# A state-space layer with experts: scan in two channel halves, C products on GpSimd, B products on ScalarE, convolution out of PSUM

### What does this kernel compute?

```python
xn = layernorm(x)
# state-space branch: 512 inner channels, 16 states, 4 taps
xc, z = split((xn @ fc1_w.T + fc1_b) @ in_proj_w.T)
u  = silu(causal_conv4(xc, conv_w) + conv_b)
dt_low, Bm, Cm = split(u @ x_proj_w.T, [16, 32])
dt = softplus(dt_low @ dt_proj_w.T + dt_proj_b)
A  = -exp(A_log)
for t in time:                       # h: channels x states
    h   = exp(dt[t] * A) * h + (dt[t] * u[t]) * Bm[t]
    y[t] = sum_over_states(h * Cm[t])
y   = (y + u * D) * silu(z)
ssm = (y @ out_proj_w.T) @ fc2_w.T + fc2_b
# expert branch: top 2 of 8 experts, gates renormalised
moe = sum_over_top2(gate * (xn @ We[e] + be[e]))
out = x + ssm + moe
```

### What was edited?

The scan goes through the channels in two halves: 16 states of the first two channel blocks, then 16 of the other two. All products with B are on ScalarE, in pieces of 256 columns. All products with C are on GpSimd, one of 128 x 512 for each step; TensorE turns each of them five to seven steps later into two accumulating banks, which ScalarE empties once for each half. The convolution is one ScalarE pass from PSUM and three VectorE taps from PSUM, with the chunk's edge added on GpSimd. All expert adds are on VectorE, into an accumulator preloaded with the residual. The dt projection uses split fp32r operands, and softplus takes its first exponential straight from PSUM. Turned x has three PSUM banks, and all jobs share three others by a fixed table; expert, z and xc jobs run in one piece.

```diff
+TURN_LAG = (7, 7, 6, 6) + (5,) * 28
+X_BANKS, JOB_BANKS = 3, 3
+PROD_SLOTS = 6
+H_SLOTS = 4
+Q_XC = ((5,), (8,), (13,), (17,))
+Q_Z = ((15,), (19,), (21,), (23,))
+Q_MOE = ((2,), (4,), (6,), (7,), (18,), (25,), (38,), (40,), (42,), (50,), (51,), (53,), (58,), (59,), (60,), (62,))
+Q_SILU = 27
...
-        xb = sb("xb", [P, 2, TB, DI])
+        xb = sb("xb", [P, 2, TB, HD])
-        h = sb("h", [P, 2, DT, CT])
+        h = sb("h", [P, H_SLOTS, HK, CT])
-        prod = sb("prod", [P, 2, DT // 2, CT - C0])
+        prod = sb("prod", [P, PROD_SLOTS, CT])
-        ps_x = [psum(f"ps_x{i}") for i in range(2)]
-        ps_h = psum("ps_h")
-        ps_a = [psum(f"ps_a{i}") for i in range(ZB)]
-        ps_f = [psum(f"ps_f{i}") for i in range(FRONT_BANKS)]
-        ps_s = [psum(f"ps_s{i}") for i in range(SIDE_BANKS)]
+        ps_x = [psum(f"ps_x{i}") for i in range(X_BANKS)]
+        ps_a = [psum(f"ps_a{i}") for i in range(ACC_BANKS)]
+        ps_j = [psum(f"ps_j{i}") for i in range(JOB_BANKS)]
...
+            def multiply_c(ck, i):
+                m, kk = i // HK, i % HK
+                pool.wait_ge(scan_done, ck.count(STEPS, i + 1))
+                if kk == 0:
+                    pool.wait_ge(c_loaded[m % 4], ck.count(4 * UNITS, 16 * (m // 4 + 1)))
+                wait(pool, prod_turned, ck.count(STEPS, unit_before(PROD_SLOT, i) + 1))
+                pool.tensor_tensor(prod[:, PROD_SLOT[i], :], h[:, m % H_SLOTS, kk, :], c_wide[:, m % 4, :],
+                                   ALU.mult).then_inc(prod_ready, 1)
...
+            def scale_b(ck, m, t):
+                half, n = m // NSTATE, m % NSTATE
...
+                if t == 0:
+                    wait(act, x_filled, ck.count(STEPS, HK * (m - 1)))
+                act.activation(xb[:, m % 2, t, :], duT[:, t, half * HD:(half + 1) * HD], ACT.Identity,
+                               scale=bc[:, ck.part, t, n:n + 1]).then_inc(xb_ready, 1)
...
+            def tap(f, k, i):
+                bank = bank_of((XC, k))
+                w, back = HIST - 1 - i, i + 1
...
+                dve.scalar_tensor_tensor(u[:, f.part, k, back:CT], bank[:, 0:CT - back], cw[:, k, w:w + 1],
+                                         u[:, f.part, k, back:CT], ALU.mult, ALU.add).then_inc(conv_chain, 1)
...
             def turn_x(ck, q):
+                m, kk = q // HK, q % HK
+                if kk == 0:
+                    pe.wait_ge(xb_ready, ck.count(TB * UNITS, TB * (m + 1)))
+                wait(pe, scan_done, ck.count(STEPS, unit_before(X_SLOT, q) + 1))
                 for t in range(TB):
+                    last = pe.transpose(ps_x[X_SLOT[q]][:, t * P:(t + 1) * P], xb[:, m % 2, t, kk * P:(kk + 1) * P], ident[:])
                 last.then_inc(x_filled, 1)
-            def turn_h(ck, n, t):
...
+            def turn_prod(ck, i):
+                half, at = i // (STEPS // 2), i % (STEPS // 2)
+                pe.wait_ge(prod_ready, ck.count(STEPS, i + 1))
...
+                for t in range(TB):
+                    col = t % 2 * HD + i % HK * P
+                    last = pe.matmul(ps_a[t // 2][:, col:col + P], prod[:, PROD_SLOT[i], t * P:(t + 1) * P], ident[:],
+                                     start=at == 0 and t % 2 == 0, stop=at == STEPS // 2 - 1 and t % 2 == 1,
+                                     is_transpose=True, skip_group_check=True)
+                last.then_inc(prod_turned, 1)
...
                 for q in range(STEPS):
                     if has_steps:
                         turn_x(ck, q)
+                    for i in range(STEPS):
+                        at = i + TURN_LAG[i % (STEPS // 2)]
+                        if at == q and has_steps:
+                            turn_prod(ck, i)
+                        if at == q + STEPS and follows(ck, has_back, has_steps):
+                            turn_prod(b, i)
```

More of the change, by code:

```diff
@@ L26 @@
 BIG = 3.0e38
-EXP_CAP = 40.0
 EXP_AND_LN = 6
 RATIO = 2
[L32 to L65, removed]
+LN_CAP = 2.0 ** 60
@@ L66 @@
+Q_ACC = (38, 6)
+Q_GATE_Y = (4, 5, 12, 13)
+Q_EDGE = (8, 9, 10, 11, 12)
+Q_EDGE_ADD = 22
+Q_SILU = 27
+Q_TOP2 = tuple(range(37, 50))
+Q_E2 = 52
+Q_SHARE = (53, 54, 55, 56, 57, 58)
+Q_STATS = (39, 40, 41, 42)
+Q_AGGR = 47
 Q_NORM = 52
-Q_XB0 = 60
+Q_LOAD_X, Q_STORE_C, Q_LOAD_RES = 6, 38, 53
 XNT, LOGIT, LOGIT_TURN, XC, XDBL, BC, DELTA, DUT = "xnT", "logit", "logit_turn", "xc", "xd", "bc", "dt", "duT"
 GT, YG, OUT, Z, MOE = "gT", "yg", "out", "z", "moe"
[L73 to L78, removed]
@@ L95 @@
 SIDE_AT = {job: i for i, job in enumerate(SIDE)}
+BANK = {**numbered(XNT, (0, 1)), (LOGIT, 0): 0, (LOGIT_TURN, 0): 0, **numbered(XC, (0, 1, 0, 2)),
+        (XDBL, 0): 2, (BC, 0): 2, **numbered(DELTA, (0, 1, 0, 2)), **numbered(DUT, (0, 1, 0, 2)),
+        (GT, 0): 2, **numbered(YG, (0, 1, 2, 0)), **numbered(OUT, (1, 1, 2, 2)), **numbered(Z, (1, 1, 0, 1)),
+        **numbered(MOE, (2, 2, 1, 2, 0, 2, 0, 1, 1, 2, 1, 1, 0, 2, 1, 1))}
+BANK_JOBS = [sorted((job for job in PLACES if BANK[job] == bank), key=lambda job: PLACES[job][0])
+             for bank in range(JOB_BANKS)]
+assert all(PLACES[job][-1] < PLACES[later][0] for jobs in BANK_JOBS for job, later in zip(jobs, jobs[1:]))
 class Chunk:
@@ L245, in mamba_moe_kernel @@
         prep_split = sem("prep_split")
-        x_loaded = [sem(f"x_loaded{i}") for i in range(RATIO)]
+        bias_set = sem("bias_set")
+        x_loaded = sem("x_loaded")
+        res_loaded = [sem(f"res_loaded{i}") for i in range(RATIO)]
         out_stored = [sem(f"out_stored{t}") for t in range(4)]
@@ L315, in turn_xd, with turn_xbc @@
         def turn_xd(pe, bank):
+            for i, g in product(range(DT), range(3)):
+                at = i * XR + g * 32
+                last = pe.transpose(bank[:, at:at + 32], s_xp[0:32, i * P:(i + 1) * P], ident[0:32, 0:32])
+            return last
+        def turn_xbc(pe, bank):
             for i in range(DT):
-                last = pe.transpose(bank[:, i * XD:(i + 1) * XD], s_xp[:, i * P:(i + 1) * P], ident[0:XD, 0:XD])
+                last = pe.transpose(bank[:, i * 32:(i + 1) * 32], s_xp[BC0:BC0 + 32, i * P:(i + 1) * P],
+                                    ident[BC0:BC0 + 32, BC0:BC0 + 32])
             return last
@@ L321, in turn_dt @@
             for i in range(DT):
-                last = pe.transpose(bank[0:R, i * P:(i + 1) * P], s_dt[:, i, :], ident[:])
+                last = pe.transpose(bank[0:XR, i * P:(i + 1) * P], s_dt[:, i, :], ident[:])
             return last
@@ L361, in mamba_moe_kernel, with moe_added_at, front_count, bank_of @@
         N_LN = 2 * TB
[L362 to L378, removed]
+        N_ADD = 2 * len(Q_MOE)
+        N_CONV = DT * HIST
+        N_EDGE = len(Q_EDGE) + 1
         N_NORM = 4 + TB
         N_GATE = len(Q_TOP2) + len(Q_SHARE)
+        def moe_added_at(ck, i, j):
+            return moe_added, ck.count(N_ADD, 2 * i + j + 1)
         def side_count(ck, job):
[L384 to L393, removed]
+            filled = len([other for other in SIDE[:SIDE_AT[job] + 1] if side_ran(ck, other)])
+            return filled if ck.is_int() and ck.index == 0 else ck.count(NS, filled - NB)
+        def front_count(f, job):
+            return f.count(NF, FRONT_AT[job] + 1)
+        def bank_of(job):
+            return ps_j[BANK[job]]
         def front_taken(f, job):
@@ L433, in side_ran, with bank_before, unit_before @@
             return 0 < c.index <= CHUNKS if job in BACK_PLACES else 0 <= c.index < CHUNKS
+        def bank_before(ck, job):
+            users = BANK_JOBS[BANK[job]]
+            for back in range(1, 2 * len(users) + 1):
+                at = users.index(job) - back
+                c, other = ck.step(at // len(users)), users[at % len(users)]
+                if front_ran(c) if other in FRONT_PLACES else side_ran(c, other):
+                    return front_taken(c.step(1), other) if other in FRONT_PLACES else side_taken(c, other)
+            return None
+        def unit_before(slots, i):
+            at = i - 1
+            while slots[at % STEPS] != slots[i]:
+                at -= 1
+            return at
+        PROD_SLOT = [i % PROD_SLOTS for i in range(STEPS)]
+        X_SLOT = [q % X_BANKS for q in range(STEPS - 1)] + [1]
         def slot_before(ck):
@@ new lines, in steps @@
+            def steps(ck, has_back=True, has_front=True, has_norm=True, has_steps=True):
+                f, b, g = ck.step(1), ck.step(-1), ck.step(2)
+                for q in range(STEPS):
+                    if has_norm and q == Q_LOAD_X:
+                        load_x(g)
+                    if has_back:
+                        for t in range(TB):
+                            if q == Q_OUT[t][-1] + 2:
+                                store(b, t)
+                    if has_front and q == Q_STORE_C:
+                        store_c(f)
+                    if has_front and q == Q_LOAD_RES:
+                        load_residual(f)
+                    if q % 2 == 1:
+                        m = (q + 5) // 2
```

(118 more changed lines are left out.)

688 lines of the change are left out of this document (271 added, 417 removed).

### What does the profiler show before the change?

How to read it: one execution, slowest core, us unless ns; L and a number is a source line. 1 busy time by engine, 2 the same in 40 slices (tenths; PEclk the granted TensorE clock), 3 DMA queues, 4 the chain that set the end, 5 groups by cost and what they waited for, 6 DMA issues and landing times.

```text
span 4569.6 us, 93122 instructions
## 1 busy us (share of the span) xinstructions
PE 4006.9 (88%) x24732; PEld 3104.5 (68%) x24732; DVE 4026.3 (88%) x5415; ACT 3248.6 (71%) x5110; POOL 3376.1 (74%) x3986
## 2 busy tenths in 40 slices
PE   4888888989899888898888988888898989888888
PEld 2667666766676676666666766766676767667667
DVE  2799988899988898898989889998899998989998
ACT  3776777767777677777777776677776777766775
POOL 2778777777777787777877777876777777778775
PEclk7999999999999999999999999999999999999999
DMA  1000000000000000000000000000000000000000
GB/s 53 19 20 27 21 26 24 27 23 22 25 25 27 20 27 21 26 25 27 22 23 24 25 27 20 27 22 25 24 27 23 22 25 25 27 21 26 23 21 22
DMA packets 82126, 112.49 MB, mean 25 GB/s; under 512 B 11577, under 2 KB 48450, under 8 KB 81522
## 3 DMA queue, kind: packets, MB, share of 16 engines
q1 hardware_dynamic: 81522, 105.62, 7.6%
HBM read 88.29 MB, written 17.30 MB: 23 GB/s over the span
## 4 chain that ended last, share of the span: by engine, by line
PE 55%; DVE 21%; issue 16%; ACT 4%; DVEq 2%; POOL 0%; SPq 0%; DMA 0%; ACTq 0%; POOLq 0%
PE ps_s L1125 21%; PE ps_x L1233 12%; DVE h L1050 10%; PE ps_f L1125 7%; PE ps_h L1243 6%; PE ps_a L1254 5%; DVE yT L1066 4%; DVE acc L1036 2%; ACT dA L850 2%; PE ps_f L1183 1%; DVE dt L1003 1%; ACT L739 1%; DVE xnT L984 1%; DVE xc L995 1%; DVE wide L1015 1%
## 5 line engine op out<-in xcount | busy, mean ns | idle before, releaser
L1050 DVE TENSOR_TENSOR_SCAN h<-dA,state,ps_x 128x512 f32<-128x512 f32 x2048 | 2597.5, 1271 | 441.3 <-PE ps_x L1233 315.2
L662 POOL TENSOR_TENSOR prod<-h,c_wide 128x512 f32<-128x512 f32 x1024 | 1314.6, 1284 | 574.1 <-DVE h L1050 526.0
L850 ACT ACTIVATE dA<-dt,A 128x512 f32<-128x512 f32 x2048 | 1424.6, 713 | 17.3 <-DVE h L1050 15.4
L1233 PE MATMUL ps_x<-ident,xb 128*128 128x128 f32 x8192 | 1257.0, 276 | 133.3 <-DVE h L1050 111.2
L1233 PEld LDWEIGHTS ps_x<-ident,xb 128*128 128x128 f32 x8192 | 1000.9, 142 | 427.1 <-DVE h L1050 196.5
L1125 PE MATMUL ps_s<-w_exp,xnT 128*128 128x512 f32 x3072 | 975.7, 426 | 79.8 <-DVE acc L1036 61.5
L833 ACT ACTIVATE xb<-duT,bc 128x512 f32<-128x512 f32 x1024 | 728.7, 715 | 401.7 <-PE ps_x L1233 379.6
L651 POOL TENSOR_SCALAR xb<-duT,bc 128x512 f32<-128x512 f32 x1024 | 702.1, 693 | 214.1 <-PE ps_x L1233 184.8
L1243 PE MATMUL ps_h<-ident,h 128*128 128x128 f32 x4096 | 642.5, 280 | 178.6 <-DVE h L1050 165.1
L1125 PEld LDWEIGHTS ps_s<-w_exp,xnT 128*128 128x128 f32 x3072 | 499.9, 189 | 328.1 <-issue 170.8
L1066 DVE SCALAR_TENSOR_TENSOR yT<-ps_h,bc,yT 128x512 f32<-128x512 f32 x960 | 694.3, 723 | 0.8 <-PE ps_h L1243 0.8
(11 more groups left out here) (123 smaller groups left out, 4155.3 us busy)
## 6 DMA issues: line engine op xcount, KB each, us to landing
c_wide<-c_rows SPq DMA_DIRECT2D x256, 256.0 KB, 3.2
xin<-in_L_attn_x_dram SPq DMA_DIRECT2D x32, 512.0 KB, 3.9
out_dram<-acc SPq DMA_DIRECT2D x128, 128.0 KB, 1.7
xb<-in_L_attn_in_proj_w_dram SPq DMA_DIRECT2D x1, 1024.0 KB
yT<-in_L_ffn_We_dram SPq DMA_DIRECT2D x1, 1024.0 KB
u<-in_L_ffn_We_dram SPq DMA_DIRECT2D x1, 1024.0 KB
xb<-in_L_attn_fc_w_dram SPq DMA_DIRECT2D x2, 256.0 KB
xb<-n_L_attn_out_proj_w_dram SPq DMA_DIRECT2D x1, 512.0 KB
```

What stands on the lines that cost most here:

```text
L662: pool.tensor_tensor(prod[:, half, :, :], h[:, n % 2, ks, C0:CT], c_wide[:, n // CB % 2, n % CB:n % CB + 1, :].to_broadcast([P, DT // 2, C ...
L850: act.activation(dA[:, k, :], dt[:, ck.part, k, :], ACT.Exp, scale=A[:, k, n:n + 1]).then_inc(dA_ready, 1)
L1050: dve.tensor_tensor_scan(h[:, n % 2, k, :], dA[:, k, :], ps_x[q % 2][:], state[:, slot_before(ck), n, k:k + 1], ALU.mult, ALU.add).then_in ...
L1233: last = pe.transpose(ps_x[q % 2][:, t * P:(t + 1) * P], xb[:, n % 2, t, k * P:(k + 1) * P], ident[:])
```

### How long did it take before?

| what | before |
|---|---|
| time, median of 3 runs | 4584.21 us (4581.3 to 4586.48) |
| the profiled execution's own time, and its span | 4571.59 us, 4569.6 us |
| instructions | 93122 |
| granted TensorE clock | 0.985 of full |
| VectorE: first y products, history copies ahead of the convolution | 46.5 us, 64.0 + 56.6 us |
| VectorE: expert adds (672 + 96) | 310.9 + 45.3 us |
| ScalarE: taps, D products, first exponential of dt | 272.2, 92.2, 79.8 us |
| ScalarE: 128 table loads of 1283 ns | 82.1 + 41.1 + 41.1 us |
| GpSimd: B products, convolution adds and first taps | 702.1, 490.7, 98.8 us |
| GpSimd: expert adds | 163.8 + 23.5 us |
| TensorE: dt projection, 256 records | 145.3 us |

### What was predicted before the run?

The prediction took the kernel before to be bound by VectorE and TensorE together, both busy 88% of the span; after the change, 3920 us of TensorE work plus 460 us idle gave 4380 us, range 4230 to 4560.

### Did it help?

The edit hardly moved the run time (+0.27%).

The changed kernel took 4597.51 us (median of 20 runs, 4583.78 to 4604.9), the kernel before 4584.48 us beside it: a ratio of 1.0027 with a 95% interval of 1.002 to 1.0035. Differences in us are between the medians of two kernels, and can be some 5 us off: the 133 us further down are 128 us by the ratios.

The account below looks back on a forecast made before the run.

Parts of the forecast that it names:

- The work of the engines: Busy times after the change: TensorE about 3920 us, ScalarE about 3850, VectorE about 3560, GpSimd near 3300.
- The terms that I named: ScalarE: products from 729 to 1925 us, 646 us leave; GpSimd: 702 + 491 + 99 and 187 us swapped for 1024 C products.
- the some 90 us that I had taken off: TensorE sheds some 90 us in the dt projection and turns as many blocks as before.
- the 470 ns of the nearest row: ScalarE's 4096 B products of 256 columns cost 470 ns each, 1925 us in all.
- The waits that should go: TensorE's 165 us at the turns of h should go, and part of its 111 us at the turns of x.
- with 460 us idle left: TensorE's idle time falls from 563 to 460 us beside 3920 us of work, giving 4380 us.
- The slower side that I named: TensorE and ScalarE, coupled through the shorter xb buffer, wait for each other's long steps: 750 us idle, 4670 us; slower 0.16.

### Why was the prediction wrong?

**The main cause of the outcome.** A time of 4380 us was forecast, 204 us below the kernel before, and 4597.5 us was measured. The change does take work away, but it lets GpSimd's list and VectorE's list cross. At step 46 GpSimd must wait until VectorE has added the last output tile of the previous chunk behind scan 49, because its dt times u product overwrites what that output job reads. GpSimd stands still for 4.0 us in 30 of the 32 chunks (120 us in the trace), and everything behind it in its list with it: the clamp for which ScalarE's Ln waits, and behind the Ln the decays that VectorE scans with. With this wait taken away (the output jobs read weights in place of y, with every job at its step and the same list of work), the kernel took 4464.5 us instead of 4597.5 us, 0.9748 of the kernel before instead of 1.0027. With the clamps on GpSimd gone as well it took 4406.5 us, 0.9615. So 133 us hung on that wait. Whether the other 58 us hung on the 79 us of GpSimd's work in the clamps or on the shorter chain from Exp to Ln, no run separates.

**The work of the engines: right within 4%, for TensorE by luck.** I expected 3920 us of TensorE, 3850 of ScalarE, 3560 of VectorE and 3300 of GpSimd; measured were 3905, 3709, 3671 and 3221 us. The terms that I named add up to 3799 us for ScalarE and 3212 us for GpSimd, so I had put 50 and 90 us on top without a reason. On VectorE the times of the groups fell by 453 us together, where I had forecast 466, but records that had overlapped others went with them, and the busy time fell by only 355 us. TensorE's 3905 us hide a lower clock: worked out from the granted clock in the traces, it ran at 0.50 for 445 us, 379 of them busy, against 138 and 98 us in the old kernel. If work at 0.50 takes twice as long, an estimated 189 us of its busy time are the clock's, against 49 us before; without them its work fell from 3958 to 3716 us, by far more than the some 90 us that I had taken off. The B products of 256 columns lasted 498 ns, not the 470 ns of the nearest row, but the records of one engine overlap, so that 4096 of them kept it busy for 1840 us, 449 ns each. The Trainium skill says in "ScalarE: Activation LUTs", section "What ACT_TABLE_LOAD costs", that an activation with one pointer operand takes about 280 ns and 0.833 ns for each column, which is an estimated 493 ns here, and that successive ones overlap by some 93 ns; the trace agrees in both, with 498 ns for one product and 0.89 us for two in a row.

**The waits that should go: right.** TensorE's 165 us ahead of the turns of h are gone with those turns, and its 111 us for scans ahead of the turns of x fell to 4 us with the third bank. Of what took their place I had named only one in words, the turns of x, which now wait 161 us for ScalarE's products; the expert jobs wait 243 us.

**The step that failed: "with 460 us idle left".** TensorE was idle for 697 us (span 4602.8 less 3905.4 busy), 604.5 us with the stop taken away, and 561 us with the clamps gone too. I read TensorE's idle time from the waits of the old kernel, took off what the change removes, and put a round sum for what it adds. The stop that it adds can't be read from the old trace, but it could be read from the diff: the last output job in steps 47 and 48 with its add at 49, the first dt times u product at 40 + 6 = 46, and a wait of the latter for all output adds. In the old kernel the output jobs ended at step 24, and its first dt times u product stood at step 50. The Trainium skill says in "TensorE: Matmul & The Clock Gate", section "Architectural detail: the array is 16× 32×32, not 1× 128×128", that ScalarE and VectorE take their instructions strictly first in, first out, and so does each of GpSimd's cores; the trace agrees, since scan 47 of the chunk looked at ended at 2177.07 us and GpSimd began its product only at 2182.62 us, behind the job that had to wait and the clamp.

**The slower side that I named: not the main mechanism.** I gave a time of 4670 us if the shorter buffer between ScalarE and TensorE passed on their long steps, the unsplit jobs and the two Silu with their table loads. With that handover taken apart (TensorE turned weights in place of the products, and neither engine waited for the other), the kernel gained 33 us, and 16 us once GpSimd was on time. With the two Silu in separate places it became 77 us slower, about the 82 us of the added table loads. The long stretch does cost something: scan 28 waited 4.27 us behind it in the chunk looked at, the step there took 5.55 us instead of 2.13 us in the old kernel (which has its own long steps elsewhere), and TensorE's clock fell behind it in each of 28 chunks. How much of this could be had back without added loads is not shown, and the unsplit jobs were not tried. The large waits that the trace books on the buffer (477 us of ScalarE) were slack that moved elsewhere: ScalarE, freed from it, waited 367 instead of 217 us for the clamp.

**What was right in the end.** Without the stop and the clamps the kernel takes 4406 us, inside the range of 4230 to 4560 us that was predicted for the change itself. The sum did not come true even so: it is 3843 us of busy TensorE and 561 us of idle, not 3920 and 460. That run leaves out y, the wait and the clamps rather than meeting them, so it shows the price and is no finished kernel. Among the longest steps that remain are those at 13 and 27, with 3.3 and 5.55 us.

### What carries over to other kernels?

When engines run fixed lists in order, list for each wait the step at which it stands and the step at which its releaser runs: here a wait at step 46 for something at step 49 stopped an engine that was busy for only 70% of the span, in 30 of 32 chunks. A wait that occurs once for each chunk, with one releaser and always the same length, was the better suspect here: taking away its 120 us gained 133 us, while taking away 477 us in 347 short pieces gained 33 us. And a job moved to cure one wait can make another on the PSUM bank that it uses: with the last output job two steps earlier, it stood behind another in its bank, and the kernel gained only 18 us. Test a wait first by taking away its reason, with every job left in place.

### What did the runs show of the hardware that was not expected?

Some stops are followed by a stretch of lower TensorE clock. The mean granted clock fell from 0.985 to 0.952 of full. Windows of 4 us of the changed kernel (busy us of PE, PEld, DVE, ACT and POOL with their counts, then granted clock, DMA share and GB/s):

```profile
2096.00:2100.00 4.00, 2.83 (x26) 2.58 (x24) 4.00 (x6) 4.00 (x10) 3.18 (x5) 1.00 0.24 56
2100.00:2104.00 4.00, 2.13 (x13) 1.69 (x14) 4.00 (x6) 2.77 (x6) 2.43 (x4) 0.78 0.28 89
2104.00:2108.00 4.00, 4.00 (x15) 3.39 (x14) 1.14 (x2) 2.53 (x5) 3.94 (x5) 0.50 0.03 9
2108.00:2112.00 4.00, 4.00 (x27) 3.68 (x26) 3.13 (x5) 3.05 (x7) 2.71 (x3) 0.86 0.18 60
2112.00:2116.00 4.00, 4.00 (x26) 3.46 (x25) 3.96 (x5) 3.96 (x8) 1.78 (x2) 1.00 0.20 66
```

TensorE is busy for 2.83 and 2.13 of 4 us, and then works a whole window at 0.50, the lower of its two levels (1.2 GHz). Four turns of x took 1.06 us there and 0.60 us at 1.00:

```profile
2106.15 1.06 PE L1183 MATMUL ps_x<-ident,xb 128*128 128x128 f32 x4
...
2113.89 0.60 PE L1183 MATMUL ps_x<-ident,xb 128*128 128x128 f32 x4
```

This drop, at step 12, does not stand behind GpSimd's stop: there the clock stayed at 1.00 in the chunk of the timeline (2176 to 2192 us). Over the third to the thirtieth chunk the clock fell at steps 11 or 12 in 24 of the 28, at steps 28 or 29, behind the two Silu, in all 28, and between steps 51 and 60, in the backlog behind the stop, in 26. These last came in 11 chunks with the stop taken away and in none with the clamps gone as well; the drops behind the Silu stayed in all 28. So part of the stop's price was paid in clock: with it taken away the same list of matmuls kept TensorE busy for 3851 instead of 3905 us, 275 instead of 379 of them at 0.50. These 54 us are part of the 147 us between the two profiled executions.
